# Experts stage: GpSimd does the gate multiply and the residual add of each combination

## The edit

VectorE keeps the two scaled additions, which now count in `mix`, and does them behind the other work of the item. A new function `close` on GpSimd multiplies by the gate and adds the residual. In each batch GpSimd gathers eight tiles, then closes one tile before each further gather, and closes the last eight at the end. SyncE's store waits for the close.

```diff
--- before.py
+++ after.py
@@ -1534,7 +1534,7 @@
         rows_of = lambda dram, j: dram[j // NBLK][j % NBLK * P:j % NBLK * P + P, :]
 
         S = {n: sems.take("ex_" + n) for n in
-             ("nx xT xhi xlo lgm gu sil hm t2 hhi hlo y ya yd whi wlo step exp cum place table back0 back1 back2 back3 done").split()}
+             ("nx xT xhi xlo lgm gu sil hm t2 hhi hlo y ya yd whi wlo step exp cum place table back0 back1 back2 back3 mix scaled done").split()}
         s_xs = [sems.take(f"ex_xs{i}") for i in range(XR)]
         s_ys = [sems.take(f"ex_ys{i}") for i in range(YR)]
         s_back = [sems.take(f"ex_g{i}") for i in range(GR)]
@@ -1593,7 +1593,7 @@
                 sp.dma_start(res[:, t % OR, :], x1[:, t, :]).then_inc(s_res[t % OR], 16)
 
             def store_out(t):
-                sp.wait_ge(S["done"], 4 * t + 4)
+                sp.wait_ge(S["done"], t + 1)
                 sp.dma_start(out[:, t, :], res[:, t % OR, :]).then_inc(s_out[t % OR], 16)
 
             sp.dma_start(g2[:], A["g2"].to_broadcast([P, D])).then_inc(L["g2"], 16)
@@ -1724,11 +1724,24 @@
                     last = (h + 1) * NBLK - 1
                     pool.wait_ge(s_ys[i], 16 * ((last - i) // YR + 1))
                 for t in range(h * NT, h * NT + NT):
+                    if t >= h * NT + GR:
+                        close(t - GR)
                     if t >= GR:
-                        pool.wait_ge(S["done"], 4 * (t - GR) + 4)
+                        pool.wait_ge(S["mix"], 2 * (t - GR) + 2)
                     for k in range(2):
                         nc.gpsimd.indirect_dma_start(back[:, t % GR, k, :], None, y_sorted[h],
                                                      bass.IndirectOffsetOnAxis(row[:, k, t:t + 1], 0)).then_inc(s_back[t % GR], 16)
+                for t in range(h * NT + NT - GR, h * NT + NT):
+                    close(t)
+
+            def close(t):
+                if t == 0:
+                    pool.wait_ge(L["row"], 16)
+                pool.wait_ge(S["mix"], 2 * t + 2)
+                nc.gpsimd.tensor_tensor(x2[:, t, :], x2[:, t, :], bc[:, 0, t // NT, :], ALU.mult).then_inc(S["scaled"], 1)
+                pool.wait_ge(s_res[t % OR], 16 * (t // OR + 1))
+                pool.wait_ge(S["scaled"], t + 1)
+                nc.gpsimd.tensor_tensor(res[:, t % OR, :], res[:, t % OR, :], x2[:, t, :], ALU.add).then_inc(S["done"], 1)
             pool.wait_ge(S["place"], 2)
             scatter(0)
             scatter(1)
@@ -1846,19 +1859,14 @@
 
             def combine(t):
 
-                h, r = t // NT, t % GR
-                if t == 0:
-                    dve.wait_ge(L["row"], 16)
+                r = t % GR
                 dve.wait_ge(s_back[r], 32 * (t // GR + 1))
                 dve.wait_ge(S["yd"], t + 1)
                 for k in range(2):
                     v.scalar_tensor_tensor(out=x2[:, t, :], in0=back[:, r, k, :], scalar=top[3 - k][:, t:t + 1], in1=x2[:, t, :],
-                                           op0=ALU.mult, op1=ALU.add).then_inc(S["done"], 1)
-                    dve.wait_ge(S["done"], 4 * t + k + 1)
-                v.tensor_tensor(x2[:, t, :], x2[:, t, :], bc[:, 0, h, :], ALU.mult).then_inc(S["done"], 1)
-                dve.wait_ge(S["done"], 4 * t + 3)
-                dve.wait_ge(s_res[t % OR], 16 * (t // OR + 1))
-                v.tensor_tensor(res[:, t % OR, :], res[:, t % OR, :], x2[:, t, :], ALU.add).then_inc(S["done"], 1)
+                                           op0=ALU.mult, op1=ALU.add).then_inc(S["mix"], 1)
+                    if k == 0:
+                        dve.wait_ge(S["mix"], 2 * t + 1)
 
             v.tensor_scalar(ms[:], ms[:], 1.0 / D, EPS_RMS, ALU.mult, ALU.add).then_inc(L["ms"], 1)
             dve.wait_ge(L["root"], 1)
@@ -1900,12 +1908,12 @@
                     shares()
                 if n < ITEMS:
                     hidden(n)
-                if n in COMBINE:
-                    combine(COMBINE[n])
                 if 1 <= n <= ITEMS:
                     h_lo(n - 1)
                 if 2 <= n <= ITEMS + 1 and tile_of(n - 2) is not None:
                     add_shared(n - 2)
+                if n in COMBINE:
+                    combine(COMBINE[n])
 
         @block.tensor
         def _(pe):
```

## The computation

```python
topw, topi = jax.lax.top_k(rw, 2)
topw = jax.nn.softmax(topw, axis=-1)
combine = jnp.sum(jax.nn.one_hot(topi, 8) * topw[..., None], axis=1)
shared = _swiglu(xf, sW1, sW2, sW3)
h = silu(einsum('td,efd->etf', xf, eW1)) * einsum('td,efd->etf', xf, eW3)
eo = einsum('etf,edf->etd', h, eW2)
specialist = einsum('te,etd->td', combine, eo)
...
return X + (shared + specialist).reshape(B, S, d)      # the ffn
...
x = x + gb * ffn(h, ...)                                # the output
```

## The kernel as it stood

| what | value |
|---|---|
| time, three executions | 2331.79 us median (2331.2 to 2334.47) |
| span of the profiled execution | 2332.0 us |
| busy over the whole span: PE, DVE, ACT, POOL | 2047.4, 1668.4, 1464.0, 871.5 us |
| 2150 to 2200 us of 50 us: PE, DVE, POOL | 46.34, 29.49, 25.81 us busy |
| 2250 to 2300 us of 50 us: PE, DVE, POOL | 46.45, 33.70, 16.55 us busy |
| 2300 to 2332 us of 32 us: PE, DVE, POOL | 19.50, 27.53, 16.30 us busy |
| from 2160 us, VectorE: scaled addition, gate multiply, residual add | 480, 425, 425 ns each |
| GpSimd tensor-tensor of 128x2 (L1031) | 197 ns each |
| last residual add on VectorE (L1861) | starts 2328.22 us, takes 0.42 us |

### Profiler output for the unedited kernel

The page is one execution under the profiler, slowest core; times in us unless marked ns, Lnnn a source line. Parts: engine busy times, 40 slices in busy tenths (PEclk is TensorE's granted clock), DMA queues, the critical chain, the costliest instruction groups (busy, mean ns, idle before and its releaser), DMA issues. The chain is left out here.

```text
span 2332.0 us, 48690 instructions
## 1 busy us (share of the span) xinstructions
PE 2047.4 (88%) x13983; PEld 1778.9 (76%) x13983; DVE 1668.4 (72%) x4189; ACT 1464.0 (63%) x3617; POOL 871.5 (37%) x1569
## 2 busy tenths in 40 slices
PE   2899999999889899379999999899999968699997
PEld 1677777777777788368989888688888867588776
DVE  3567677767676776478888886688888857444668
ACT  2576676666667666248888885587888843245442
POOL 2243424333342433005544542155454523550505
PEclk7899999999999999699999999999999975899999
DMA  3100000000000000430000000000000012153625
GB/s 121 28 15 15 24 14 24 23 17 20 19 19 19 23 6 19 172 126 1 0 0 0 0 0 0 1 1 0 0 0 0 0 61 68 73 167 111 195 93 161
DMA packets 66377, 95.42 MB, mean 41 GB/s; under 512 B 7472, under 2 KB 56496, under 8 KB 66096
## 3 DMA queue, kind: packets, MB, share of 16 engines
q1 hardware_dynamic: 60080, 76.97, 10.3%
q0 software_dynamic: 6144, 16.79, 2.2%
HBM read 51.00 MB, written 38.54 MB: 38 GB/s over the span
## 5 line engine op out<-in xcount | busy, mean ns | idle before, releaser
L398 POOL TENSOR_SCALAR wa_prob<-wa_prob,wa_rinv 128x192 f32<-128x192 f32 x512 | 243.4, 491 | 545.9 <-DVE wa_rinv L567 545.8
L1098 ACT CAST la_pThi<-la_b_t 128x512 fp32r<-128x512 f32 x512 | 293.0, 588 | 139.7 <-PE la_b_t L1414 131.7
L1169 DVE TENSOR_TENSOR la_pTlo<-la_b_t,la_pThi 128x512 fp32r<-128x512 f32 x520 | 346.7, 684 | 44.4 <-ACT la_pThi L1098 41.9
L1037 POOL TENSOR_SCALAR la_prob<-la_prob,la_rinv,la_level 128x1024 f32<-128x1024 f32 x256 | 305.8, 1205 | 76.7 <-DVE la_rinv L1280 76.7
L1271 DVE TENSOR_REDUCE la_nmax<-la_b_s 128x1 f32<-128x1024 f32 x256 | 311.2, 1216 | 21.8 <-PE la_b_s L1403 21.7
L1414 PE MATMUL la_b_t<-la_ident,la_prob 128*128 128x128 f32 x2048 | 304.6, 277 | 11.6 <-DVE la_pTlo L1169 5.3
L1111 ACT ACTIVATE la_prob<-la_b_s,la_nmax 128x1024 f32<-128x1024 f32 x256 | 288.4, 1127 | 7.3 <-DVE la_nmax L1271 5.3
L1414 PEld LDWEIGHTS la_b_t<-la_ident,la_prob 128*128 128x128 f32 x2048 | 236.0, 141 | 63.0 <-DVE la_pTlo L1169 35.8
L1423 PE MATMUL la_b_o<-la_pThi,la_v_st 128*128 128x256 f32 x1024 | 271.1, 298 | 0.0
L1423 PE MATMUL la_b_o<-la_pTlo,la_v_st 128*128 128x256 f32 x1024 | 255.3, 282 | 0.0
L1403 PE MATMUL la_b_s<-la_khi,la_q_now 128*128 128x512 f32 x512 | 219.5, 429 | 13.9 <-ACT la_prob L1111 13.9
(11 more groups left out here) (318 smaller groups left out, 5420.2 us busy)
## 6 DMA issues: line engine op xcount, KB each, us to landing
x_sorted<-la_zeros SPq DMA_DIRECT2D x10, 1024.0 KB, 10.8
ex_arena<-x_sorted SPq DMA_DIRECT2D x80, 128.0 KB, 2.3
y_sorted<-ex_arena SPq DMA_DIRECT2D x80, 128.0 KB, 1.7
ex_arena<-in_experts SPq DMA_DIRECT2D x9, 768.0 KB, 4.2
wa_xa<-in_x SPq DMA_DIRECT2D x8, 512.0 KB, 5.2
wa_v_st<-wa_v_st SPq DMA_DIRECT2D x16, 256.0 KB, 3.0
wa_xr<-in_x SPq DMA_DIRECT2D x8, 512.0 KB, 3.9
x_scratch<-wa_xr SPq DMA_DIRECT2D x8, 512.0 KB, 2.7
```

What stands on the lines that cost most here:

```text
L398: x = nc.gpsimd.tensor_scalar(p, p, rinv[:, r, hd:hd + 1], 1.0, ALU.mult, ALU.mult)
L1037: nc.gpsimd.tensor_scalar(p, p, rinv[:, h:h + 1], level[:, h, j:j + 1], ALU.mult, ALU.mult).then_inc(S["pn"], 1)
L1098: nc.scalar.copy(pT[0][:, 4 * j:4 * j + 4, h % 2, :], b_t[j % 2][:].rearrange("p (k n) -> p k n", k=4)).then_inc(S["thi"], 1)
L1169: return nc.vector.tensor_tensor(out, psum, hi.bitcast(F32), ALU.subtract)
```

## On the chip

New time over old: 1.0048, so close to no change.

The changed kernel takes 2344.56 us (median, 2340.34 to 2351.03) beside 2332.13 us (2330.27 to 2338.64) for the kernel before: a ratio of 1.0048, 95% interval 1.0035 to 1.0062, or 11.2 us more (8.2 to 14.5; the two medians lie 12.4 us apart). Forecast were 2338 us and slower. In the profiled executions the first batch's gathers begin anywhere from 2151.33 to 2161.50 us, under code that hardly differs up to there. So the traces are compared by two distances: from the first gather of the first batch to the first gather of the second, and from there to the end.

What follows compares the result with a forecast made beforehand. Combinations bound the last stage before, GpSimd the tail after: second-batch gathers begin at 2266 us (18.6 us gained, 6 us stall), plus a 73.6 us tail gives 2339.6, less a little for freer gathers: 2338 us, range 2325 to 2348 us.

Steps and rivals of the forecast that it cites:

- GpSimd is the path in the tail: From the second batch's first gather to the end GpSimd bounds the kernel: 73.6 us, where it took 53.4.
- The price of one operation of 256 columns: On GpSimd, about 0.74 us, from 3.45 us for 1536 columns and 0.2 us for two columns.
- gathers and closes together: Second batch on GpSimd: 42.3 us of gathers, as before, plus 28 us for sixteen closes of about 1.75 us.
- the end behind the last operation: At the kernel's end, the last store takes 3.3 us, as it did after the last combination before.
- the first batch's combinations come off TensorE's path: Before the second batch's gathers, VectorE's two remaining operations, about 1.0 us, fit in slack behind work TensorE waits for.
- 12.6 were forecast: The second batch's gathers begin 12.6 us sooner, at 2266 us.
- 18.6 gained at the combinations: In the second batch's sparse items, 1.16 us come back at each of sixteen combinations: 18.6 us.
- a stall of TensorE: SyncE waits for the first close, ending near 2180 us, before loading further blocks from about 2168 us: 6 us charged.
- the 6 us forecast: Whole kernel: 2338 us against 2332.13 before; slower by over 0.2% given a chance of 0.61.

Runs made afterwards that it cites:

- a variant with narrow closes: Changed kernel, but in the second batch GpSimd's multiply and add treat only the first 32 of 256 columns, the rest left out; 2337.86 us, ratio 1.0018 to the kernel before.

## Afterwards

### Why the prediction was right, and where its sizes were off

The main cause of the measured 11.2 us: the gate multiply and the residual add of the second batch's sixteen tiles (a pair of them is a close) were put on the engine that already set the pace there. GpSimd issues two gathers for each tile. In the kernel before, 53.4 us pass from the first gather of the second batch to the end of the kernel, and for 42.3 of them the gathers ran back to back. With 1.5 to 1.6 us of multiply and add for each tile added to the same engine, this tail became 71.9 us. Giving these sixteen closes back to VectorE, and leaving those of the first batch on GpSimd, brought a tail of 55.0 us and a kernel 16.3 us faster than the changed one.

The whole result splits into three steps that were measured: the new order on VectorE alone gained 14.7 us against the kernel before, the first batch's closes on GpSimd cost 9.6 us of that again, and the second batch's closes cost 16.3 us. Each of these is known to some 4 to 6 us.

- The forecast said that GpSimd is the path in the tail: right. It gave the tail 73.6 us; 71.9 were measured. The price of one operation of 256 columns, 0.74 us, worked out from one of 1536 columns and one of two, was met (0.74 and 0.73 us). Two errors partly cancelled: gathers and closes together were put at 70.3 us and took 65.0 (a close was put at 1.75 us with its wait and the last eight took 1.57 us each; the gathers, put at 42.3 us for all 32, ran a little faster too), and the end behind the last operation was put at 3.3 us and took 6.9. That the tail came out within 2 us is in part luck.
- The end: the forecast took the last store for the end, as before the change. But GpSimd's closing instruction, a drain, is over only 5.4 us behind its last operation, at 2337.4 us, and SyncE, done at 2333.9 us, waits for the barrier until then. Before, the drain was over at 2326.2 us, in the shadow of VectorE's last combinations; now 3.5 us of it are exposed.
- The forecast said that the first batch's combinations come off TensorE's path: right, but the size was off, and this is the term that made the forecast too low. From the first gather of the first batch to the first gather of the second it took 120.4 us before and 115.6 after. That is a gain of 4.8 us, where 12.6 were forecast: 18.6 gained at the combinations, less 6 for a stall of TensorE. The stall was rightly seen, in its place and its chain: the first close stood behind sixteen gathers, SyncE waited for it with the block loads behind it, and TensorE stood 6.9 us. It cost more than the gap, as the first matmuls behind it ran at half clock: one group took 2.92 us where it takes 1.39. With the first close placed behind eight gathers the gap was gone, and this part took 105.9 us, 9.7 us less than in the changed kernel (the times show 4.9 us) and 14.5 us less than before the change.
- Of the 4 us between these 14.5 and the 18.6 forecast, short waits of TensorE make up 2.1 us; the rest stays open.
- The forecast put the gain in the first batch down to the offload and the new order together: two operations less on VectorE, and those that stay placed behind the work that TensorE waits for. It was the order. With all four operations left on VectorE and only placed behind the low half of the hidden tile, for which TensorE waits, this part took 103.9 us, and the kernel 2320.30 us, 14.7 us less than before. The change thus combined a good step with one that cost more than it, and the forecast did not price the two apart.
- The time, 2344.56 us, lies in the forecast range of 2325 to 2348 us; the change itself, 11.2 us, was nearly twice the 6 us forecast.

The Trainium skill, in "GPSIMD Engine Reference", section 8 (Key points), says that for elementwise work VectorE is structurally about twice as fast. The traces agree roughly: 0.74 us on GpSimd for the multiply that took 0.425 on VectorE. The same section says that GpSimd shares its SBUF interfaces with VectorE and contends with VectorE's instructions of two SBUF inputs. The traces fit that, with an effect too small for the result: the second batch's gathers averaged 1.03 us in the kernel before, with all four operations on VectorE, and 0.96 us in the changed kernel, with two. No run sets this contention apart from other differences between them.

Of the slower matmuls behind TensorE's 6.9 us gap the rows say: granted clock 0.50 from 2176 to 2184 us, which is 1.2 GHz, and 1.00 up to 2172 us and again from 2186 us on, which is 2.4 GHz. The Trainium skill, in "TensorE: Matmul & The Clock Gate", Part 1, says that the throttled state is the default and activity releases it; the trace agrees, in that the clock fell while no matmul ran and rose behind the matmuls that followed.

### What to carry to other kernels

Before work goes to an engine with a low busy share, look at that engine's timeline in the very stretch that ends the kernel: before the change GpSimd was busy for 37% of the span, yet its gathers ran back to back for most of the tail, and some 25 us of closes (sixteen at 1.57 us) put there made the tail 18.5 us longer. When a change both moves work and reorders it, try the order alone; here it was the whole gain. And where one queue both waits for results and feeds another engine, a late first result stops the feed: here SyncE waited for the first close with the block loads behind it, TensorE stood 6.9 us, and it paid again with half the clock for the matmuls that followed.

### What the hardware showed that was not expected

In each of the six traces (the kernel before, the changed one and four variants) GpSimd's drain at the block's end is over about 5.4 us (5.37 to 5.43) after its last instruction ends, whether that is a gather (before: 2320.86 to 2326.2 us), an add of 256 columns (changed: 2331.95 to 2337.4) or one of 32 (a variant with narrow closes: 2329.26 to 2334.7). The record before, where the drain already starts under the gathers (duration ns min/median/max, first and last start):

```profile
L1487 POOLq DRAIN  x1: 18933/18933/18933, 2307.3 to 2307.3; - x1
```

It costs nothing while another engine works on for longer; where GpSimd finishes last, it lengthens the kernel, in the changed kernel by 3.5 us.
